# Sharing out eight PSUM banks: three for scores, two for turned blocks, three in a ring for everything else

### Which function is being tuned?

```python
att = jnp.einsum('bhqd,bhkd->bhqk', q, k) * (1.0 / math.sqrt(hd))
att = jnp.where(causal[None, None, :, :], att, -jnp.inf)
probs = jax.nn.softmax(att, axis=-1)
fire = jax.nn.sigmoid(st * (probs - thr))
mod = probs * (fire + lk * (1.0 - fire))
mod = mod / (jnp.sum(mod, axis=-1, keepdims=True) + 1e-08)
y = jnp.einsum('bhqk,bhkd->bhqd', mod, v)
...
x = _layernorm(x + (y @ W_proj + b_proj))
t = x @ W_in + b_in
topv, topi = jax.lax.top_k(softmax(t @ W_gate + b_gate), 2)   # route
mid = jax.nn.relu(jnp.einsum('nd,edh->neh', t, W1) + b1)
eout = jnp.einsum('neh,ehd->ned', mid, W2) + b2
out = _layernorm(x + (route-weighted sum of eout) @ W_out + b_out)
```

### What was edited?

PSUM is shared out anew: three banks for the scores, so that each of a head's three bankfuls has its own; two for the turned blocks, used in turn by chunk; and a ring of three for all other work and for the early experts' tiles and the folding, the bank of each use picked ahead of time by a table. The scores are multiplied two steps ahead of their exponentials and not one, and the modulation comes nine steps after the head's start and not ten. An early tile's second multiplication has a bank of its own, at least three steps after the first. Scatters of the third unit come every two steps and not three; tiles of the second unit every 5 and not 5.5. On ScalarE, within a step, the copies out of the shared ring come behind the tanh and the exponentials. Late tiles use two score banks and two banks of turned blocks in turn.

```diff
-BANK_FREED_AT = [-1, 0, 0, 1]
+BANK_FREED_AT = [-3, -1, -1, 0]
+SBANKS, TBANKS, RBANKS = 3, 2, 3
-SCORES_LAG, T_LAG, TANH_LAG, STT_LAG = -1, 7, 8, 10
+SCORES_LAG, T_LAG, TANH_LAG, STT_LAG = -2, 7, 8, 9
-SCATTER_EVERY = [3, 3, 3, 2, 1]
+SCATTER_EVERY = [3, 3, 2, 2, 1]
-TILE_EVERY = [5.5, 5.5, 3, 2, 2]
+TILE_EVERY = [5.5, 5, 3, 2, 2]
...
+def place(step, name, which, back=False):
+
+    while step in TAKEN or max(BUSY[step], BUSY[step + 1]) >= RBANKS:
+        step += -1 if back else 1
+    TAKEN.add(step)
+    BUSY.update((step, step + 1))
+    USES.append((step, 2, name, which))
+    return step
...
+        if j and at < LATE_AT:
+            at = max(at, ats[-1] + 3, downs[-1] - 1)
+        if j % XG == 0:
+            XTS.append((place(at - 3, "xt", (u, j // XG), back=(at >= LATE_AT)), u, j // XG))
+            at = max(at, XTS[-1][0] + 2)
+        if at < LATE_AT:
+            at = place(at, "up", (u, j))
+            downs.append(place(at + 3, "down", (u, j)))
+        else:
+            downs.append(at + 4)
...
+    RELU_AT.append([at + 1 for at in ats])
+    KEEP_AT.append([at + 1 for at in downs])
...
+for at, steps, name, which in USES:
+    free = [n for n in range(RBANKS) if held[n][0] <= at]
+    assert free, (at, name, which)
+    n = max(free, key=lambda n: (-held[n][0], n))
+    BANK[name, which], PREVIOUS[name, which] = n, held[n][1]
+    held[n] = (at + steps, (name, which))
...
-        sbank = ps("sbank", [P, 2, 512])
-        tbank = ps("tbank", [P, CHUNKS, 512])
-        moebank = ps("moebank", [P, 512])
-        misc = ps("misc", [P, 2, 512])
+        sbank = ps("sbank", [P, SBANKS, 512])
+        tbank = ps("tbank", [P, TBANKS, 512])
+        misc = ps("misc", [P, RBANKS, 512])
...
-                if n:
-                    pe.wait_ge(s_mod, m - CHUNKS + 1)
+                if m >= TBANKS:
+                    pe.wait_ge(s_mod, m - TBANKS + 1)
...
-                    if n:
-                        pe.wait_ge(s_keep, n)
+                    misc_free("up", (u, j))
...
-              bank = sbank[:, (CHUNKS * n + Q_BANK[i]) % 2, Q_COL[i]:Q_COL[i] + w]
+              bank = sbank[:, Q_BANK[i], Q_COL[i]:Q_COL[i] + w]
```

More of the change, by code:

```diff
@@ L3 @@
 from concourse import mybir
+import collections
 from contextlib import ExitStack
@@ L77 @@
 IDS_AT = [r + 8 for r in ROUTE_AT]
-SCATTER_EVERY = [3, 3, 3, 2, 1]
+SCATTER_EVERY = [3, 3, 2, 2, 1]
 SCATTER_AT = [[r + 9 + d * i for i in range(2 * n)] for r, d, n in zip(ROUTE_AT, SCATTER_EVERY, NU)]
-TILE_EVERY = [5.5, 5.5, 3, 2, 2]
 LATE_AT = STEPS * B + 12
-TILE_AT = []
+TILE_EVERY = [5.5, 5, 3, 2, 2]
+FOLD_AT, FOLD2_AT = [], []
+C2_AT = STEPS + 5
+USES = [(-9, 1, "vec", 0), (-8, 1, "xT", 0), (-7, 1, "q", 0), (-6, 1, "k", 0), (-5, 1, "v", 0),
+        (2, 1, "wiT", 0), (3, 2, "wgf", 0)]
+for b in range(B):
+    o = STEPS * b
+    if b:
+        USES += [(o + XT_AT, 2, "xT", b), (o + Q_AT, 2, "q", b), (o + K_AT, 2, "k", b), (o + V_AT, 2, "v", b)]
+    USES += [(o + at, 5, f"pv{g}", b) for g, at in enumerate(PV_AT)] + [(o + at, 2, f"yt{g}", b) for g, at in enumerate(YT_AT)]
+    USES += [(o + YOT_AT, 2, "yT", b), (o + PROJ_AT, 2, "proj", b), (o + T1T_AT, 2, "t1T", b), (o + H_AT, 2, "h", b),
+             (o + GATE_AT, 2, "gate", b)]
+USES += [(at, 2, "cnt", u) for u, at in enumerate(CNT_AT)]
+USES += [(C2_AT, 2, "turn", E), (C2_AT + 2, 9, "fold", E)]
+TAKEN = {use[0] for use in USES}
+assert len(TAKEN) == len(USES)
+BUSY = collections.Counter(at + i for at, steps, _, _ in USES for i in range(steps))
+assert max(BUSY.values()) <= RBANKS
+def place(step, name, which, back=False):
[5 more added lines that the diff above has]
+    return step
+for e in range(E):
+    FOLD_AT.append(place(6 if not e else max(6 + 6 * e, FOLD2_AT[-1] + 1), "turn", e))
+    FOLD2_AT.append(place(FOLD_AT[-1] + 2, "fold", e))
+TILE_AT, RELU_AT, DOWN_AT, KEEP_AT = [], [], [], []
+XTS = []
 for u in range(len(UNITS)):
@@ L88 @@
         t0 = max(t0, LATE_AT)
-    ats = []
+    ats, downs = [], []
     for j in range(TILES[u]):
-        ats.append(t0 if not j else ats[0] + int(TILE_EVERY[u] * j) if ats[-1] < LATE_AT else ats[-1] + 2)
+        at = t0 if not j else int(ats[0] + TILE_EVERY[u] * j) if ats[-1] < LATE_AT else ats[-1] + 2
+        if j and at < LATE_AT:
[8 more added lines that the diff above has]
+            downs.append(at + 4)
+        ats.append(at)
     TILE_AT.append(ats)
-def lags(at, u):
-    return (1, 4, 5) if at >= LATE_AT else (2, 4, 5) if TILE_EVERY[u] > 5 else (1, 2, 3)
-RELU_AT, DOWN_AT, KEEP_AT = [[[at + lags(at, u)[k] for at in TILE_AT[u]] for u in range(len(UNITS))] for k in range(3)]
+    DOWN_AT.append(downs)
+    RELU_AT.append([at + 1 for at in ats])
+    KEEP_AT.append([at + 1 for at in downs])
 LATE_TILE = sum(at < LATE_AT for ats in TILE_AT for at in ats)
+for ats in (TILE_AT, DOWN_AT):
+    flat_ats = [at for u in ats for at in u]
+    assert flat_ats == sorted(flat_ats)
+XTS.sort()
+assert [(u, g) for _, u, g in XTS] == sorted((u, g) for _, u, g in XTS)
 XLOAD_AT = [s[-1] + 1 for s in SCATTER_AT]
@@ L114 @@
 T1B_AT = [STEPS * b + 97 for b in range(B)]
-FOLD_AT = [6 + 7 * e for e in range(E)]
-C2_AT = STEPS + 6
 END = max(LN2B_AT) + 4
[L121 to L143, removed]
+USES.sort(key=lambda use: use[0])
+BANK, PREVIOUS = {}, {}
+held = [(-99, None)] * RBANKS
+for at, steps, name, which in USES:
[4 more added lines that the diff above has]
+    held[n] = (at + steps, (name, which))
+COUNTED = [[(name, which) for _, _, name, which in USES if BANK[name, which] == n and name not in ("up", "down", "turn", "fold", "wiT", "wgf")]
+           for n in range(RBANKS)]
+TURN = {use: i + 1 for uses in COUNTED for i, use in enumerate(uses)}
 XT_OF = [(u, g) for u in range(len(UNITS)) for g in range(GROUPS[u])]
@@ L160 @@
              for j in range(TILES[u])] for u in range(len(UNITS))]
-def misc_use(name, which):
-    return USE_NO[name, which]
 def misc_bank(name, which):
-    return USE_NO[name, which] % 2
+    return BANK[name, which]
 def misc_turn(name, which):
-    return (USE_NO[name, which] + 1) // 2
+    return TURN[name, which]
 def mod_place(n):
@@ L333, in weights, with up_bank, down_bank @@
             return ering[:, :, :].rearrange("p r n -> p (r n)")[:, start + first:start + last]
[L335 to L341, removed]
+        def up_bank(u, j):
+            n = TILE0[u] + j
+            return sbank[:, n % 2, :] if n >= LATE_TILE else misc[:, misc_bank("up", (u, j)), :]
+        def down_bank(u, j):
+            n = TILE0[u] + j
+            return (tbank[:, n % 2, :] if n >= LATE_TILE else misc[:, misc_bank("down", (u, j)), :])[:, 0:C]
         qk_dram = [nc.dram_tensor(f"{n}_scratch", (B, 3, HD, H, T), BF16).ap() for n in "qk"]
@@ L369, in build @@
         s_c2st = sem("s_c2st")
-        misc_filled = [sem(f"misc_filled{n}") for n in range(2)]
-        misc_emptied = [sem(f"misc_emptied{n}") for n in range(2)]
+        misc_filled = [sem(f"misc_filled{n}") for n in range(RBANKS)]
+        misc_emptied = [sem(f"misc_emptied{n}") for n in range(RBANKS)]
         s_q32 = sem("s_q32")
@@ L526, in _ @@
                 for e in range(E):
-                    if step == FOLD_AT[e] + 5:
+                    if step == FOLD2_AT[e] + 3:
                         sp.wait_ge(s_folded, e + 1)
@@ L744, in tanh @@
                     act.wait_ge(s_mod, m - TRING + 1)
-                a.activation(tring[:, m % TRING, 0:w], tbank[:, c, 0:w], ACT.Tanh, bias=hb[:, n % H:n % H + 1],
+                a.activation(tring[:, m % TRING, 0:w], tbank[:, m % TBANKS, 0:w], ACT.Tanh, bias=hb[:, n % H:n % H + 1],
                              scale=hs[:, n % H:n % H + 1]).then_inc(s_tanh, 1)
@@ L767, in _ @@
                             a.dma_start(out_t[b], osb[:, :, :]).then_inc(s_out, 16)
+                if step == 2:
+                    act.wait_ge(s_wiT, 1)
+                    a.activation(wiT[:, :], misc[:, misc_bank("wiT", 0), 0:C], ACT.Copy).then_inc(s_wiT, 1)
+                for e in range(E):
+                    if step == FOLD_AT[e] + 1:
+                        act.wait_ge(s_fturn, e + 1)
+                        if e >= 2:
+                            act.wait_ge(s_fmul, e - 1)
+                        a.activation(w2T[:, e % 2, :], misc[:, misc_bank("turn", e), :], ACT.Copy).then_inc(s_fturned, 1)
+                if step == C2_AT + 1:
+                    act.wait_ge(s_fturn, E + 1)
+                    a.activation(b2T[:, :], misc[:, misc_bank("turn", E), 0:E], ACT.Copy).then_inc(s_fturned, 1)
+                for c in range(CHUNKS):
+                    n, r = divmod(step - TANH_LAG - T_AT[c], NT)
+                    if r == 0 and 0 <= n < HEADS:
+                        tanh(n, c)
+                n, sub = divmod(step, NT)
+                for i in STEP_TILES[sub] if n < HEADS else []:
+                    q = Q_ORDER[i]
+                    w = P * (q + 1)
+                    act.wait_ge(s_max, NT * n + SHARERS[i])
+                    if i == 0 and n >= ERING:
```

(90 more changed lines are left out.)

### What did one profiled run look like?

One profiled execution on the slowest core, in us unless ns is written; L12 is line 12 of the kernel. 1 busy time (PEld: TensorE's weight loads), 2 busy tenths in 40 slices (PEclk: granted clock), 3 DMA queues, 4 the chain that ended last, 5 costly groups with the idle time before them and its releaser, 6 DMA issues.

```text
span 973.4 us, 18680 instructions
## 1 busy us (share of the span) xinstructions
PE 730.4 (75%) x5729; PEld 532.5 (55%) x5729; DVE 686.5 (71%) x1894; ACT 625.8 (64%) x1631; POOL 574.6 (59%) x787
## 2 busy tenths in 40 slices
PE   2578687777577688886896878887886799879580
PEld 1455454444344466665665656654665677678580
DVE  3487867776977578788886777888785887465551
ACT  3499868987598678776885777766785576220110
POOL 5457546645588665454876777636965478317413
PEclk8599999898899799998998999898997999789785
DMA  3812202100131225432443443432534355779851
GB/s 92 257 54 67 66 16 52 50 28 28 52 128 44 71 78 158 123 118 63 134 150 109 116 135 115 124 96 71 162 127 125 102 172 172 249 215 289 283 186 40
DMA packets 95447, 114.78 MB, mean 118 GB/s; under 512 B 11076, under 2 KB 62839, under 8 KB 95351
## 3 DMA queue, kind: packets, MB, share of 16 engines
q1 hardware_dynamic: 88086, 103.65, 34.7%
q0 software_dynamic: 4096, 8.40, 2.7%
q10 hardware_dynamic: 3168, 1.57, 0.5%
HBM read 89.39 MB, written 24.71 MB: 117 GB/s over the span
## 4 chain that ended last, share of the span: by engine, by line
PE 40%; DVE 19%; ACT 12%; issue 10%; POOL 9%; DMA 6%; SPq 3%; ACTq 0%; POOLq 0%; DVEq 0%; PEldq 0%
PE tbank L1135 8%; PE misc L1150 8%; ACT ering L824 6%; DVE modt L876 5%; PE sbank L1216 5%; PE moebank L1202 5%; PE moebank L1189 5%; ACT tring L745 4%; POOL ering L612 3%; DVE nmax L935 3%; PE misc L1163 2%; POOL w2f L685 2%; DVE w2f L955 2%; POOL slot_in L675 2%; DMA w2f<-slot_out,sidx 2%
## 5 line engine op out<-in xcount | busy, mean ns | idle before, releaser
L612 POOL TENSOR_TENSOR ering<-ering,rden 128x512 f32<-128x512 f32 (+3 forms) x512 | 355.4, 720 | 262.8 <-DVE rden L863 261.1
L935 DVE TENSOR_REDUCE nmax<-sbank 128x1 f32<-128x512 f32 (+3 forms) x512 | 236.7, 484 | 127.4 <-PE sbank L1218 123.7
L824 ACT ACTIVATE ering<-sbank,nmax 128x512 f32<-128x512 f32 (+3 forms) x512 | 267.2, 535 | 70.8 <-DVE nmax L935 69.2
L745 ACT ACTIVATE tring<-tbank,hb,hs 128x512 f32<-128x512 f32 (+1 forms) x384 | 271.7, 710 | 55.6 <-PE tbank L1135 51.0
L1135 PE MATMUL tbank<-ident,ering 128*128 128x128 f32 x1280 | 223.3, 292 | 48.7 <-DVE modt L876 38.3
L876 DVE SCALAR_TENSOR_TENSOR modt<-tring,ha,tbank 128x512 f32<-128x512 f32 (+1 forms) x384 | 247.5, 646 | 1.8 <-DMA slot_in<-modt 1.8
L1216 PE MATMUL sbank<-kstack,qstack 128*128 128x512 bf16 (+3 forms) x512 | 149.8, 319 | 109.6 <-ACT ering L824 90.2
L1135 PEld LDWEIGHTS tbank<-ident,ering 128*128 128x128 f32 x1280 | 147.8, 150 | 91.2 <-issue 37.4
L1216 PEld LDWEIGHTS sbank<-kstack,qstack 128*128 128x128 bf16 x512 | 52.0, 102 | 188.1 <-ACT ering L824 133.0
L824 ACT ACTIVATION_READ_ACCUMULATOR ering<-sbank,nmax 128x1 f32 x512 | 109.6, 214 | 0.0
L1218 PE MATMUL sbank<-causal,identb 128*128 128x128 bf16 x512 | 103.6, 229 | 0.0
(11 more groups left out here) (173 smaller groups left out, 825.1 us busy)
## 6 DMA issues: line engine op xcount, KB each, us to landing
wt<-w_folded SPq DMA_DIRECT2D x80, 320.0 KB, 3.5
wt<-L_ffn_W_pack SPq DMA_DIRECT2D x80, 258.0 KB, 2.8
qstack<-q_scratch SPq DMA_DIRECT2D x192, 32.0 KB
ering<-w_folded SPq DMA_DIRECT2D x19, 320.0 KB, 5.0
xg<-slot_in SPq DMA_DIRECT2D x21, 256.0 KB, 3.5
slot_out<-yb SPq DMA_DIRECT2D x21, 256.0 KB, 4.0
ering<-L_ffn_W_pack SPq DMA_DIRECT2D x19, 258.0 KB, 4.1
q_scratch<-qpart SPq DMA_DIRECT2D x24, 128.0 KB
```

What stands on the lines that cost most here:

```text
L612: g.tensor_tensor(e, e, rden[:, n % ERING, i:i + 1].to_broadcast([P, w]), ALU.mult).then_inc(s_prob, 1)
L745: a.activation(tring[:, m % TRING, 0:w], tbank[:, c, 0:w], ACT.Tanh, bias=hb[:, n % H:n % H + 1], scale=hs[:, n % H:n % H + 1]).then_inc(s ...
L824: a.activation(ering[:, n % ERING, P_OFF[q]:P_OFF[q] + w], sbank[:, (CHUNKS * n + Q_BANK[i]) % 2, Q_COL[i]:Q_COL[i] + w], ACT.Exp, bias=nm ...
L935: v.tensor_reduce(nmax[:, n % ERING, i:i + 1], sbank[:, (CHUNKS * n + Q_BANK[i]) % 2, Q_COL[i]:Q_COL[i] + w], AX.X, ALU.max, negate=True). ...
```

### How long did it take before?

| | before |
|---|---|
| median of 3 runs | 977.85 us (977.5 to 978.57) |
| profiled execution | 976.04 us |
| span in its trace | 973.4 us |
| TensorE busy | 730.4 us (75%) |
| VectorE busy | 686.5 us (71%) |
| ScalarE busy | 625.8 us (64%) |
| GpSimd busy | 574.6 us (59%) |
| mean granted TensorE clock | 0.907 |

### What happened to the run time?

Faster: a run takes 0.89% less time than it did.

| | before | after |
|---|---|---|
| median of 4 runs | 978.21 us (977.5 to 980.19) | 969.82 us (968.65 to 971.1) |
| ratio to before | | 0.9911 (95%: 0.9891 to 0.9931) |
| profiled execution / its span | 976.04 / 973.4 us | 968.65 / 966.8 us |
| mean granted TensorE clock | 0.907 | 0.906 |
| expert tiles early / late | 64 / 35 | 60 / 39 |

The account below looks back on a forecast made before the run. It took the ring of waits between engines in the heads, none of them full, as the bound. The sum was 977.9 - 22 (scores) - 6 (experts' bank) + 9 (turned banks), about 959 us, between 934 and 984 us, 8 times in 10.

Parts of the forecast that it names:

- the exchange of banks: Score and turned banks: a third score bank wins about 22 us, two turned banks lose about 9 us.
- the losses: Terms against the change: modulation waits with two turned banks, about 9 us; copies last on ScalarE, slight delay, no number.
- delay the turned inputs slightly: ScalarE's order: copies put last hold back the turned inputs a little; no size given.
- 22 us won at the scores: Score banks in the heads: a quarter of TensorE's 90.2 us wait for exponentials counted as real, about 22 us.
- The turned blocks: Two turned banks: TensorE's 38.3 us wait for modulation grows by half, half of that counts, about 9 us lost.
- its strongest rival: Two turned banks set the pace: 1002 us at worst, more likely about 985; no own chance, slower overall 0.24.
- The experts' bank: Separate banks for up and down: the experts' 16.0 us wait mostly goes, about 6 us on the path.
- The tail: From 860 us on, 113.4 us: late tiles grow no more than a few either way; nothing counted.

### Why was the prediction right in its direction and wrong in its size and causes?

Forecast were 959 us and a gain of 19 us, chiefly from the score banks; measured were 969.82 us and 8.4 us. That the direction was right, and that the range held the time, was luck: the exchange of banks on which the forecast rested lost time, and the part that won it stood among the losses.

**The main cause of the gain: ScalarE's order.** The prediction said of the copies put last only that they delay the turned inputs slightly, and gave them no term in the sum. They are the main cause of the gain. With the copies moved last alone, the kernel before took 964.3 us (ratio 0.9877, 12 us less); with them put back first in the changed kernel it took 986.32 us (ratio 1.0102), at a lower granted clock. The trace of the kernel before shows how (timeline: start us, us, engine line operation, idle before and releaser):

```profile
198.78 0.61 PE L1135 MATMUL tbank<-ident,ering 128*128 128x128 f32 x4
198.98 0.69 DVE L935 TENSOR_REDUCE nmax<-sbank 128x1 f32<-128x512 f32 x1
...
200.12 0.60 ACT L697 ACTIVATE yraw<-misc 128x512 f32<-128x512 f32 x1 [1.30 <-PEq L1155]
...
200.61 0.77 ACT L745 ACTIVATE tring<-tbank,hb,hs 128x512 f32<-128x512 f32 x1
...
201.27 0.69 ACT L824 ACTIVATE ering<-sbank,nmax 128x512 f32<-128x512 f32 x1
...
202.10 0.28 PE L1216 MATMUL sbank<-kstack,qstack 128*128 128x256 bf16 x1 [1.03 <-ACT ering L824]
```

ScalarE stands idle for 1.30 us for a copy whose last matmul is still to come. The turned chunk behind it was there at 199.39 us (198.78 + 0.61; the ends of matmuls are modelled in the profile) and the row maximum at 199.67 us, but tanh starts at 200.61 and the exponential at 201.27; TensorE then waits 1.03 us for that exponential. With the copies last, in the kernel otherwise as before, the same step looks like this:

```profile
194.85 0.69 DVE L935 TENSOR_REDUCE nmax<-sbank 128x1 f32<-128x512 f32 x1
...
195.30 0.78 ACT L745 ACTIVATE tring<-tbank,hb,hs 128x512 f32<-128x512 f32 x1 [0.42 <-PE tbank L1135]
...
195.98 0.68 ACT L791 ACTIVATE ering<-sbank,nmax 128x512 f32<-128x512 f32 x1
...
196.64 0.60 ACT L697 ACTIVATE yraw<-misc 128x512 f32<-128x512 f32 x1
196.80 0.28 PE L1216 MATMUL sbank<-kstack,qstack 128*128 128x256 bf16 x1
```

ScalarE now waits 0.42 us, for the turned chunk itself. The exponential starts 0.44 us after its row maximum is there (194.85 + 0.69) and not 1.60 us after, the copy follows it without a wait, and TensorE's next scores wait for nothing.

In all, ScalarE waited 74.9 us ahead of the copies of the weighted values and of the turned inputs in the kernel before (50.4 and 24.5), 6.1 us with the copies last alone. Its wait for turned blocks grew from 51.0 to 110.6 us at the same time, so of 69 us of waits taken away 12 us were won. The Trainium skill states on its page PSUM — Partial Sum Buffer, section Engine vs sequencer instructions, that ScalarE's queue is strict first in, first out. The trace of the kernel before agrees: the tanh did not pass the copy that waited 1.30 us.

**The step that failed in the sum: 22 us won at the scores.** The prediction took a quarter of TensorE's 90.2 us of waiting for exponentials as real time. The wait did fall, to 23.3 us, but it was not what set the pace. With two score banks, three turned banks and the old lead put back into the changed kernel, TensorE waited 85.9 us there again and the kernel took 953.53 us (ratio 0.9748), 16 us less than with the change whole. The sum had the exchange of banks as 22 - 9 = 13 us won; it lost 16 us. So whatever was won at the scores was less than what was lost at the turned blocks. What the waits at the scores cost by themselves stays open, since no kernel here had two score banks and two turned banks.

**The turned blocks: right in kind, too small.** The prediction let TensorE's 38.3 us of waiting for the modulation grow by half, and counted half of the growth, 9 us, as lost. The wait nearly tripled, to 110.4 us, and with the old score and turned banks and the old lead put back into the changed kernel it was 3.5 us. The exchange of a turned bank for a score bank, together with the longer lead of the scores, costs 16 us net; without that lead it costs 24 us (979.12 us, ratio 0.9997, against 953.53 us, ratio 0.9748). By the lag table, with two banks the second chunk of a head is turned in the very step in which VectorE modulates the third chunk of the head before, which it must wait for; with three banks, in the kernel before, it waited for a chunk modulated a step earlier. The prediction named as its strongest rival that two turned banks set the pace, at more likely about 985 us. In that the runs bear the rival out; the time stayed under it because the other parts of the change won more than the exchange lost.

**The experts' bank: 6 us forecast, not taken apart.** The ring of three and its tables are worth some 8 us together, with the copies last and the earlier modulation in place. How much of that is the experts' wait of 16.0 us was not measured.

**The tail: nothing counted, 12.7 us longer.** The prediction took the number of late tiles as the same within a few. The number was right within a few, but each of the few has a price. The placing of tiles by a table leaves 39 late and not 35: the third unit begins 10 steps sooner, but its last tile comes 8 steps later. The tail then lasts 148.1 and not 135.4 us. Tails vary between kernels: with 35 late tiles the traces show 132.6 to 140.5 us, with 39 they show 144.2 to 148.1 us, so not all of the 12.7 us need be the four tiles'. In the kernel before, the same move of four tiles lengthened the tail by 9.5 us and shortened the heads by 3.7 us, and cost 4.4 us of the measured time (982.19 us, ratio 1.0045, with an interval of 1.4 to 7.4 us).

Put together, in ratios: the copies last bring 0.9877 and the earlier modulation at most a little more (0.9827); the ring and tables, tail included, 0.9748; the score and turned banks with the lead give back 0.0163 and leave 0.9911. These steps were taken in one order; their sizes hold for that order only.

### What carries over to other kernels?

On an engine that works in program order, put what others wait for ahead of what waits for others: an instruction at the head of the queue that sits idle holds up all that is ready behind it. A long total in the table of waits is no price; ask whether the engine that waits had time to spare, and what the bank that removes the wait was doing elsewhere. When a schedule is made by a table, count what it moves out of the overlapped stretch: four tiles moved into the tail cost the kernel before 4.4 us, about half of what the change gained.

### What was not expected of the hardware?

TensorE's mean granted clock is higher in the heads than in the tail in every kernel split this way (0.91 to 0.93 against 0.82 to 0.85). The gain of the copies put last is not the clock's: two of that kernel's runs, at a mean of 0.907, took 963.93 and 964.67 us, where three runs of the kernel before on the same chip at 0.908 took 978.03 to 979.37 us. Nor is that of the fastest kernel, which was granted 0.905 to 0.910, against 0.900 to 0.913 for the kernel before beside it.

Single runs of the kernel before spread with the clock. On one chip 19 runs of the kernel before took 971.2 to 984.3 us; the fastest was granted 0.911 and the slowest 0.900. So parts of under 5 us are left open here, and some of the 19 us that the changed kernel lost with its copies put first, at 0.891 to 0.900 and not 0.906 to 0.908, may belong to the clock.
